# Head matrices mixed by TensorE as finished products, with the filling and the batch sums reordered

### What is the reference?

```python
# layer 2: feed-forward with blockwise FP4 (blocks of 16)
h = silu(fp4_linear(x, w_gate)) * fp4_linear(x, w_up);  x = x + fp4_linear(h, w_down)
# layer 3: talking heads, 16 heads of 64, 16 memory keys, the best 64 scores of a row kept
dots = einsum('bhid,bhjd->bhij', q, k) * scale
dots = einsum('bhij,hk->bkij', dots, pre_proj)         # heads mixed
dots = where(causal, neg, dots)
vk   = top_k(dots, 64)[0][..., -1:]
attn = softmax(where(dots < vk, neg, dots))
attn = einsum('bhij,hk->bkij', attn, post_proj)        # heads mixed
out  = einsum('bhij,bhjd->bhid', attn, v);  x = x + out @ Wo + bo
```

### Which lines change?

The product of a head's two weights (64 rows deep) is now made by TensorE for each of the 16 heads and copied to `per_head`. A DMA writes these matrices to DRAM and reads them back with the head on the partition; one matmul by a block-diagonal matrix of the mixing factors then mixes 512 columns a job, and a second trip through DRAM turns the result back. GpSimd's 80 products are gone. The hidden products of sequence 0 run within the quantising of the last sequence, the steps of the third normalisation move, the memory weights are turned before the next scores, and `take_sum` stands behind the search for the nearest eight. The third count reads the shifted scores `y`, tile by tile from the last, with a bias of 2^-126; `flips` gets one more XOR. The expert weights are loaded after the first trip.

```diff
@@ sync
-            for key in ("w_small", "w_qk", "w_fp4", "w_vo", "w_moe"):
+            for key in ("w_small", "w_qk", "w_fp4", "w_vo", "w_mix"):
...
+            for i in range(2):
+                sp.wait_ge(sem("heads_copied"), 6 * i + 6)
+                sp.dma_start(heads_store[i], per_head[i][:, :, :].rearrange("p h n -> p (h n)")).then_inc(sem(f"heads_stored{i}"), 16)
+            for i in range(2):
+                sp.wait_ge(sem(f"heads_stored{i}"), 16)
+                for k in range(PART):
+                    rows = slice(H * k, H * k + H)
+                    sp.dma_start(turned_heads[i][rows, :].rearrange("p (s n) -> p s n", n=HD),
+                                 heads_store[i][rows, :].rearrange("s (h n) -> h s n", n=HD)).then_inc(sem(f"heads_turned{i}"), 16)
+            for dst, src in loads["w_moe"]:
+                sp.dma_start(dst, src).then_inc(sem("w_moe"), 16)
+            for i in range(2):
+                sp.wait_ge(sem("mix_copied"), 5 * i + 5)
+                sp.dma_start(mixed_store[i], turned_heads[i]).then_inc(sem(f"mix_stored{i}"), 16)
...
@@ tensor
+            def head_products(i):
...
+                            last = mm(octo[4 + 2 * half + k][:, j * D:j * D + D], left[rows, 4 * k + j, :], right[rows, 4 * k + j, :], start=True, stop=True)
...
             def mix(k=1):
...
-                                last = mm(bH[:, :], (wk_s if j < 4 else wv_s)[:, c, :], mixed[:, c, :, :], start=c == 0, stop=c == C - 1)
...
+                        last = mm(bH[:, 0:hi - lo], spread_heads[i][:, :], turned_heads[i][:, lo:hi], start=True, stop=True)
...
+            for b in range(B):
+                if b == 3:
+                    pe.wait_ge(sem("w4_copied"), 1)
+                    gate_up(0, range(TT))
+                pe.wait_ge(sem("xq_ready"), b + 1)
...
-            gate_up(0, range(TT))
...
                 if b == B - 1:
-                    pe.wait_ge(sem("mix_copied"), 10)
+                    pe.wait_ge(sem("h_tok_done"), TT * B)
+                    mix(1)
+                    pe.wait_ge(sem("mix_copied"), 11)
+                    pe.wait_ge(sem("mix_back0"), 16 * PART)
...
                 if 0 <= g - 1:
                     values(g - 1)
+                if g and g % H == 0:
+                    turn_memory(g // H - 1)
                 if 0 <= g + 3 < HEADS:
                     scores(g + 3)
@@ scalar, count(g)
-                act.wait_ge(sem("nthr2_ready"), g + 1)
-                for t in range(TT):
-                    last = nc.scalar.activation(unread[2][:, OFF[t]:OFF[t] + NT[t]], Sx[g % 2][:, t, 0:NT[t]], ACT.Sign, bias=nthr[g % 2][1][:, t:t + 1],
+                for t in (3, 2, 1, 0):
+                    act.wait_ge(sem("y_ready"), TT * g + 4 - t)
+                    last = nc.scalar.activation(unread[2][:, OFF[t]:OFF[t] + NT[t]], y[g % 2][t], ACT.Sign, bias=least[:, :],
@@ vector
+                quant_scale(xc[:, b, :], T)
+                if b == 3:
+                    hidden(0, (0, 1))
+                quant_step(xc[:, b, :], T)
+                if b == 3:
+                    hidden(0, (2, 3))
...
-                V.tensor_scalar(flips[:, :], away[:, :].bitcast(I32), REST, None, ALU.bitwise_or).then_inc(sem("flips_ready"), 1)
+                V.tensor_scalar(flips[:, :], away[:, :].bitcast(I32), REST, TWO, ALU.bitwise_or, ALU.bitwise_xor).then_inc(sem("flips_ready"), 1)
...
-                if g > H and g % H == 1:
-                    take_sum(g // H - 1)
                 if there:
                     flip(g)
                     nearest(g, (3, 2))
                     nearest(g, (1, 0))
...
+                    if g > H and g % H == 1:
+                        take_sum(g // H - 1)
                     read_hits(g)
@@ gpsimd
-            for j in mix_jobs():
...
-                        last = Gp.tensor_tensor(mixed[:, c, :, :], w[:, c, :].unsqueeze(1).broadcast_to((P, 4, D)),
-                                         heads.unsqueeze(2).broadcast_to((P, 4, D)), ALU.mult)
...
+            for i in range(2):
+                pool.wait_ge(sem(f"mix_back{i}"), 16 * PART)
+            Gp.tensor_copy(um_turned[:, :, :], UmT).then_inc(sem("um_gathered"), 1)
```

More of the change, by code:

```diff
@@ L18 @@
 C = H * DH // P
+HD = D + MEM
+PART = P // H
+PAIRS = P // PART * HD
 NE, RH, SH = 8, 128, 4
@@ L31 @@
 REST = 0x7FFFFFFF
+TWO = 0x40000000
+LEAST = 2.0 ** -126
 WIN = 8
@@ L40, in mix_jobs @@
 def mix_jobs():
-    return iter(range(10))
+    for i in range(2):
+        for lo in range(0, PAIRS, 512):
+            yield i, lo, min(PAIRS, lo + 512)
+    yield 2, 0, 2 * D
 def unit(i):
@@ L89, in mixed_layers_kernel @@
         wo_s = sb("wo_s", [P, C, D])
-        pre_s = sb("pre_s", [P, C, H])
-        post_s = sb("post_s", [P, C, H])
+        spread_heads = [sb(f"spread_heads{i}", [P, P]) for i in range(2)]
         mk_s = sb("mk_s", [P, C, MEM])
         mv_s = sb("mv_s", [P, C, MEM])
[L94 to L97, removed]
+        mixed = sb("mixed", [P, 2 * PAIRS])
+        turned_heads = [mixed[:, PAIRS * i:PAIRS * i + PAIRS] for i in range(2)]
+        per_head = [sb(f"per_head{i}", [P, H, HD]) for i in range(2)]
+        AT, G = per_head[0][:, :, 0:D], per_head[0][:, :, D:HD]
+        Bw, UmT = per_head[1][:, :, 0:D], per_head[1][:, :, D:HD]
+        um_turned = sb("um_turned", [P, H, MEM])
+        heads_store = [nc.dram_tensor(f"heads_store{i}", [P, H * HD], F32, kind="Internal").ap() for i in range(2)]
+        mixed_store = [nc.dram_tensor(f"mixed_store{i}", [P, PAIRS], F32, kind="Internal").ap() for i in range(2)]
         Um = sb("Um", [P, 2, D])
@@ L128, in mixed_layers_kernel @@
         qe = work[:, :, :].rearrange("p t n -> p (t n)")[:, 0:TT * FI]
-        mixed_flat = mixed[:, :, :, :].rearrange("p c k d -> p (c k d)")
+        mixed_flat = mixed[:, :]
         def tiles_of(flat):
@@ L144, in mixed_layers_kernel @@
         signs = sb("signs", [P, TT])
+        least = sb("least", [P, 1])
         over = [sb(f"over{i}", [P, TT]) for i in range(2)]
@@ L184, in mixed_layers_kernel @@
         hits_in = bA[0:1, 512 - 2 * TT * WIN:512].rearrange("p (t k) -> p t k", t=TT)
-        ln3_bank = [bG, bF, bG, bI]
+        ln3_bank = [bH[:, :], bF, bG, bI]
         octo = quad + [bE[:, :], bF, bG, bH[:, :]]
@@ L198, in mixed_layers_kernel @@
                      + [(wd_raw[:, :], w_down)],
[L199 to L204, removed]
+            "w_qk": [(wq_s[:, :, :], WqT), (wk_s[:, :, :], WkT), (mk_s[:, :, :], memkT)],
+            "w_vo": [(wv_s[:, :, :], WvT), (wo_s[:, :, :], Wo), (mv_s[:, :, :], memvT)],
+            "w_mix": [(spread_heads[i][H * k:H * k + H, H * k:H * k + H], w) for i, w in enumerate((pre, post)) for k in range(PART)],
             "w_moe": [(w12_s[:, :, :], w12T), (w3_s[:, :, :], w3T), (s1_s[:, :], s1T), (s2_s[:, :], s2T),
@@ L213, in _ @@
                 sp.dma_start(xr[:, b, :], xT[b, :, :]).then_inc(sem(f"x_loaded{b}"), 16)
-            for key in ("w_small", "w_qk", "w_fp4", "w_vo", "w_moe"):
+            for key in ("w_small", "w_qk", "w_fp4", "w_vo", "w_mix"):
+                if key == "w_mix":
+                    sp.wait_ge(sem("heads_zeroed"), 1)
                 for dst, src in loads[key]:
                     sp.dma_start(dst, src).then_inc(sem(key), 16)
+            for i in range(2):
[12 more added lines that the diff above has]
+                sp.dma_start(mixed_store[i], turned_heads[i]).then_inc(sem(f"mix_stored{i}"), 16)
+                sp.wait_ge(sem(f"mix_stored{i}"), 16)
+                for k in range(PART):
+                    rows = slice(H * k, H * k + H)
+                    sp.dma_start(per_head[i][rows, :, :], mixed_store[i][rows, :].rearrange("h (s n) -> s h n", n=HD)).then_inc(sem(f"mix_back{i}"), 16)
             for b in range(B):
@@ L224, in _ @@
         def _(pe):
-            jobs = mix_jobs()
+            jobs = enumerate(mix_jobs())
+            def head_products(i):
+                pe.wait_ge(sem(("w_qk", "w_vo")[i]), LOADED[("w_qk", "w_vo")[i]])
+                left, right, kept = ((wk_s, wq_s, mk_s), (wv_s, wo_s, mv_s))[i]
+                for k in range(2):
+                    if i:
+                        pe.wait_ge(sem("heads_copied"), 6 if k == 0 else 2 * k + 2)
+                    for j in range(4):
+                        for half in range(2):
+                            rows = slice(DH * half, DH * half + DH)
+                            last = mm(octo[4 + 2 * half + k][:, j * D:j * D + D], left[rows, 4 * k + j, :], right[rows, 4 * k + j, :], start=True, stop=True)
+                            if j == 3:
+                                last.then_inc(sem(f"heads_done{half}"), 1)
+                pe.wait_ge(sem("heads_copied"), 6 * i + 2)
+                for c in range(C):
+                    for half in range(2):
+                        rows = slice(DH * half, DH * half + DH)
+                        last = mm(octo[4 + 2 * half][:, c * MEM:c * MEM + MEM], right[rows, c, :], kept[rows, c, :], start=True, stop=True)
```

(153 more changed lines are left out.)

7 lines of the change are left out of this document (1 added, 6 removed).

### Where does the old version spend its time?

How to read it: one execution, slowest core, us unless ns; L and a number is a source line. 1 busy time by engine, 2 the same in 40 slices (tenths; PEclk the granted TensorE clock), 3 DMA queues, 4 the chain that set the end, 5 groups by cost and what they waited for, 6 DMA issues and landing times.

```text
span 1095.9 us, 16200 instructions
## 1 busy us (share of the span) xinstructions
PE 958.0 (87%) x4177; PEld 597.4 (55%) x4177; DVE 881.1 (80%) x2862; ACT 744.5 (68%) x1935; POOL 560.1 (51%) x1186
## 2 busy tenths in 40 slices
PE   8848697859899998998998989988999777999998
PEld 4224355436666666666666666655666565533433
DVE  5967677659999989999998999988999894354444
ACT  5023122289999998999998999977999793412221
POOL 5906562056767766767675676754766571000000
PEclk9968898889999999999999999988999899799999
DMA  7000000000000000000000000000000000000000
GB/s 236 1 0 1 1 1 0 1 1 2 1 2 1 2 2 1 2 1 1 2 2 1 2 2 2 1 1 1 2 1 2 1 2 1 1 0 11 10 10 10
DMA packets 5533, 8.81 MB, mean 8 GB/s; under 512 B 1632, under 2 KB 3232, under 8 KB 5280
## 3 DMA queue, kind: packets, MB, share of 16 engines
q1 hardware_dynamic: 5408, 7.51, 2.1%
HBM read 6.46 MB, written 1.05 MB: 7 GB/s over the span
## 4 chain that ended last, share of the span: by engine, by line
DVE 47%; PE 27%; issue 12%; ACT 8%; POOL 3%; POOLq 1%; DVEq 1%; ACTq 1%; PEldq 0%; PEld 0%; DMA 0%
DVE Ex L957 10%; DVE top L908 7%; DVE mixed L902 6%; DVE Sx L871 4%; DVE unread L889 3%; PE bA L506 2%; PE bBC L506 2%; DVE yk L980 2%; DVE away L896 2%; PE bBC L507 2%; PE bH L525 2%; PE bFGI L525 2%; PE bFGI L507 2%; PE bFGI L394 2%; ACT Ex L642 1%
## 5 line engine op out<-in xcount | busy, mean ns | idle before, releaser
L1177 POOL TENSOR_TENSOR mixed<-Sx,nthr 128x528 f32<-128x528 f32 (+3 forms) x256 | 185.5, 757 | 11.6 <-issue 11.6
L394 PEld LDWEIGHTS bFGI<-spread,Ex 128*128 128x128 f32 x1280 | 155.5, 199 | 64.3 <-POOL spread L1196 60.1
L408 PE MATMUL bH<-turned 128*128 128x512 f32 (+3 forms) x512 | 153.1, 442 | 36.0 <-ACT turned L650 35.6
L394 PE MATMUL bFGI<-spread,Ex 128*128 128x128 f32 x1280 | 165.2, 287 | 20.8 <-POOL spread L1196 20.0
L623 ACT ACTIVATE unread<-Sx,nthr 128x144 bf16<-128x144 f32 (+3 forms) x256 | 143.9, 563 | 24.8 <-POOL nthr L1158 20.9
L408 PEld LDWEIGHTS bH<-turned 128*128 128x128 f32 x512 | 92.0, 189 | 96.5 <-issue 76.1
L631 ACT ACTIVATE unread<-Sx,nthr 128x144 bf16<-128x144 f32 (+3 forms) x256 | 143.4, 566 | 0.0
L957 DVE SCALAR_TENSOR_TENSOR Ex<-mixed,yk,Ex 128x144 f32<-128x144 f32 (+3 forms) x256 | 138.8, 595 | 1.7 <-ACT Ex L642 1.0
L642 ACT ACTIVATE Ex<-Sx,nmax 128x144 f32<-128x144 f32 (+3 forms) x256 | 125.5, 563 | 0.0
L1196 POOL TENSOR_TENSOR spread<-ident,rinv 128x512 f32<-128x512 f32 x64 | 66.6, 1041 | 86.6 <-DVE rinv L960 86.6
L908 DVE MAX8 top<-mixed 128x8 f32<-128x528 f32 (+3 forms) x256 | 110.7, 492 | 0.0
(11 more groups left out here) (295 smaller groups left out, 1887.3 us busy)
## 6 DMA issues: line engine op xcount, KB each, us to landing
xr<-in_xT SPq DMA_DIRECT2D x4, 256.0 KB, 3.6
w_s<-in_w12T SPq DMA_DIRECT2D x1, 1024.0 KB, 6.5
outT<-xc SPq DMA_DIRECT2D x4, 256.0 KB, 2.0
wq_s<-in_WqT SPq DMA_DIRECT2D x1, 512.0 KB, 3.9
wk_s<-in_WkT SPq DMA_DIRECT2D x1, 512.0 KB, 4.3
wv_s<-in_WvT SPq DMA_DIRECT2D x1, 512.0 KB, 4.3
wo_s<-in_Wo SPq DMA_DIRECT2D x1, 512.0 KB, 4.8
w_s<-in_w3T SPq DMA_DIRECT2D x1, 512.0 KB, 6.7
```

The lines of the kernel that those rows point to most:

```text
L394: last = mm(bFGI[:, k * P:k * P + P], Ex[g % 2][:, t, a:a + P], spread[:, t, :], start=True, stop=True)
L408: last = mm(bH[:, jt * P:T], u[:, jt, :], PT[:, at:at + n], start=h + jt == 0, stop=False)
L1177: Gp.tensor_tensor(y[ph][t], Sx[ph][:, t, 0:NT[t]], nthr[ph][1][:, t:t + 1].broadcast_to((P, NT[t])), ALU.add).then_inc(sem("y_ready"), 1)
```

### What were the times without the change?

| what | before |
|---|---|
| median of 3 runs (range) | 1097.38 us (1097.16 to 1098.39) |
| the profiled execution: its time, its span | 1097.65 us, 1095.9 us |
| busy: PE, DVE, ACT, POOL | 958.0, 881.1, 744.5, 560.1 us |
| share of the chain that ended last: DVE, PE, issue, ACT, POOL | 47%, 27%, 12%, 8%, 3% |
| mean granted TensorE clock | 0.95 of full speed |

### Did it help?

Change in run time: -5.5%.

| what | after |
|---|---|
| median of 4 runs (range) | 1036.26 us (1035.51 to 1037.47) |
| the kernel before, in the runs beside them | 1097.27 us |
| ratio, 95% interval | 0.945 (0.9427 to 0.9472) |
| span of the profiled execution | 1035.7 us |

What follows compares the result with a forecast made beforehand. Ahead of the search the kernel was taken as bound by VectorE, and partly by TensorE, fed by GpSimd's head products. Gains of 10 + 10 + 18 + 9 + 4 = 51 us gave 1046 us, range 1024 to 1070.

Steps and rivals of the forecast that it cites:

- The two quantising stretches: 36 to 67 and 89 to 126 us: without GpSimd's products they lose some 10 and 12 us; hidden products give 2 back.
- The feed-forward layer and what follows up to the search: From 126 to 160 us VectorE idles 10.8 us, mostly behind mixing jobs; shorter jobs and no GpSimd products gain 18 us.
- Moving the memory sum: At three batch edges, turning memory values earlier and summing after the search hides two thirds of 13.2 us: 9 us.
- The third normalisation: The reordered third normalisation, ahead of the search, gives perhaps 4 us.
- The trips through DRAM: Head matrices' round trips, four times 1.2 MB, should end under VectorE's work; nothing shows them, so the range is wide.
- The slower side: In 64 heads the third count's wait for GpSimd's shift shows: 97 us back, near 1143 us; slower given 0.05.

Runs made afterwards that it cites:

- GpSimd fills: The changed kernel with 136 GpSimd fills of 128x512 that read nothing, at the places of the products: 1045.15 us, ratio 0.9555.

### Why was the prediction right?

The main cause of the gain is that VectorE was slowed by GpSimd. Before, GpSimd multiplied weights by mixing factors while VectorE scanned and quantised, and VectorE's adds of two inputs took 1.37 us instead of 0.69. When 56 of the 80 products were left out of the kernel before, with TensorE's jobs untouched, the 64 turns got under way (by the start of the second) 32.9 us earlier, of the 52.0 that the whole change gained up to there. When 68 unused products were put back into the changed kernel, they came 37.0 us later and the kernel took 1074.64 us, 0.982 of the kernel before instead of 0.945. The second cause is TensorE's shorter mixing jobs and the new order in the feed-forward layer. There the kernel before took 75.0 us up to the first keys, 70.3 with the products left out, and the changed kernel 53.2.

The forecast was 1046 us, 51 us faster; measured were 1036.26 us, 61 us faster. The mechanism was the one forecast. Some terms were too small, by 14.9 us together, and others too large, by 5.8: that the total lies nearer than its parts is in part luck.

- *The two quantising stretches lose what the products cost, 10 us and 12 us, the second less 2 for the hidden products moved in.* The contention is right; 12.5 and 8.0 us were measured (for x from 36.4 to 28.4 us, up to the transposes behind its last round). The second is smaller since VectorE idles for 6.5 of 28 us there: TensorE starts the gate products of sequence 0 only at 88.3 us, behind the transposes of sequence 2, and VectorE's first hidden product follows at 95.2. The trace shows the wait; it was not taken away in a run.
- *Layer 1 had no term.* The same contention was there, and with the next point it is most of the missed gain: the scan, 2.0 us a sequence beside the products, took 1.2 without them, and VectorE reached the weights 5.7 us sooner. With the unused products put back, it took 2.0 again.
- *The feed-forward layer and what follows up to the search lose 18 us, since VectorE idles there mostly behind mixing jobs.* 21.8 were measured, from the last round of x to the first keys. Idle time was the greater part: VectorE's fell from 22.1 to 5.0 us there, its busy time from 52.9 to 48.2. But the 10.8 idle us that were read from 126 to 160 us did not lie mostly behind mixing jobs. Six waits for ScalarE's hidden values make up 10.4 of them (VectorE's waits before, 126 to 160 us: us, times, longest):

```profile
DVE Sx L835 <- ACT hsilu L595: 10.4, 6, 4.0
```

Four of the six, 7.1 us, end by 133.9 us, when the 6.87 us job, at 133.4 us in the chain, had hardly begun. They lie behind the first gate products, which started only after the quantising, at 126.4 us. The job itself has the last two, 3.3 us. That long jobs can cost more shows in the changed kernel: put back alone, they delayed the turns by 19.5 us, and beside the products that were put back too, by only 1.8.
- *Moving the memory sum hides two thirds of the 13.2 us that VectorE waits at three edges, 9 us.* Near: with the order at the edges undone alone, the span grew by 8.9 us, 8.0 of them in the turns, and the 13.2 us were back. Between the kernel before and the changed one the turns differ by 6.4 us only. Two reasons show in the traces. VectorE's flip now waits 1.5 and 1.6 us at two edges for a count that stands behind ScalarE's copy of the memory weights. And a wait cost less than its length: behind it the next turn took 9.4 to 9.6 us before, where most take about 10.1.
- *The third normalisation gives 4 us.* 2.8 measured up to turn 1, not undone by itself.
- *The trips through DRAM end under VectorE's work.* They did: GpSimd gathered the last piece at 138.8 us, and the first keys, at 151.0, followed VectorE's residual sum in the chain.
- *The slower side, a third count that waits for GpSimd's shift, 97 us.* It did not come: the count's 256 instructions found 0.0 us of idle time before them; ScalarE makes the softmax weights ahead of them.
- The rest, 1.1 us in the second norm and 1.8 us behind the last turn, was in no term.

### What carries over to other kernels?

Where two engines are busy side by side, compare one operation's duration with and without the neighbour at work before you count its busy time as its need: here a VectorE stretch of 31.6 us needed 19.1. When two costs hide one another, the sum of what each costs alone overstates them: here 37.0 and 19.5 us apart, but 38.8 together. Put back both, and start from both ends, as was done with the products left out of the kernel before and put back into the one after. Work taken off an engine that looks idle enough (GpSimd, 51% busy) can be the largest gain if what it does lengthens the critical engine's operations.

### What did the runs show of the hardware?

Which VectorE operations GpSimd holds up depends on what both do. Beside GpSimd products, adds of two inputs of 128x512 took 1371 ns instead of 692, operations of one input 933 instead of 424, and reductions the same 686. Beside GpSimd fills, which read nothing, the adds kept 692 ns and the operations of one input took 583. The Trainium skill, page "SBUF — State Buffer", section "Who interferes with whom", says that a VectorE instruction with two inputs in SBUF contends with a GpSimd instruction that reads SBUF and not with one that only writes, and that reductions do not contend on trn2; these runs agree, with 692 against 1371 ns, and with 686 in each. The same section of the Trainium skill says that one-input operations such as `tensor_scalar` can take a two-port mode and then contend with GpSimd; the 583 ns beside fills and 933 beside products, against 424, agree.

Not expected was that fills lengthen even short operations: one `tensor_scalar` of 32 columns (that on `qrec`) went from 181 ns to 501 beside fills, more than beside products (422).

TensorE's granted clock in the quantising of x was 0.85 of full speed before (89 to 135 us, TensorE busy for 34.5 of 46 us) and 0.69 after (70 to 98 us, busy for 16.6 of 28), means between the two levels of 1.2 and 2.4 GHz. From 76.5 to 82 us it was 0.50, the lower level, and a mixing matmul of 512 columns took 1061 ns a part; from 105 to 125 us it was 1.00, the upper level, and a part took 592 ns. The one job that stands in the chain at the lower level took 1.71 us.
